# Layer 1 cross-attention: the transposed mask added by eight 32x32 products instead of two 128x128 ones

### What does this kernel compute?

```python
def _L1_xattn_ref(values, keys, query, mask, ...):    # called as (ctx, ctx, layernorm(x), mask, ...)
    v, k, q = ...                                     # projections, split into H = 16 heads of D = 8
    score = jnp.einsum('nqhd,nkhd->nhqk', q, k)
    score = jnp.where(mask == 0, jnp.float32(-1e+20), score)
    attn = jax.nn.softmax(score / jnp.sqrt(jnp.float32(D)), axis=-1)
    out = jnp.einsum('nhqk,nkhd->nqhd', attn, v).reshape(n, lq, H * D)
    return out @ Wo.T + bo
x = x + _L1_xattn_ref(ctx_1024, ctx_1024, _layernorm(x, axis=-1), mask_Bx1xSxS2_ik0, ...)
```

### Which lines change?

The transposed mask is kept a second time with its partitions moved by 32 (partition p of the copy holds partition p+32 of the mask, and the last quarter holds the first), made by two DMAs for each batch. Each bank's mask product becomes four products of a 32x32 identity with 32 partitions of the mask; head 0 uses tiles on the diagonal of the array, head 1 the tiles one column group further, from the moved copy. The scrap output of the row maxima (`junk`) becomes bf16.

```diff
-        junk = [sb(f"junk{u}", [P, KV]) for u in range(2)]
+        junk = [sb(f"junk{u}", [P, KV], BF16) for u in range(2)]
...
+            maskR_b = [sb(f"maskR_b{u}", [P, CPB, S], BF16) for u in range(2)]
...
+                def turn_mask_t(b):
+                    sp.wait_ge(*m.mask_t_ready.after(b + 1))
+                    for lo, hi, to in ((BLK, P, 0), (0, BLK, P - BLK)):
+                        sp.dma_start(maskR_b[b % 2][to:to + hi - lo, :, :], maskT_b[b % 2][lo:hi, :, :])\
+                            .then_inc(m.mask_r_landed[b % 2].sem, 16)
...
                 set_ones(2)
+                if masked:
+                    turn_mask_t(0)
                 move_max(0, 0)
...
                     stack_q(b, 1)
+                    if masked:
+                        turn_mask_t(b - 1)
                     move_max(b - 1, 0)
...
                 move_max(B - 2, 1)
+                if masked:
+                    turn_mask_t(B - 1)
...
                     if p == 0 and j == 0:
                         pe.wait_ge(*m.mask_t_ready.after(b + 1))
-                    for w in range(2):
-                        pe.matmul(st_ps[j][:, w, :], k["ident_bf"], maskT_b[b % 2][:, 2 * j:2 * j + 2, :].rearrange("p c t -> p (c t)"),
-                                  start=True, stop=False)
+                        pe.wait_ge(*landed(m.mask_r_landed, b, 32))
+                    for i in range(P // BLK):
+                        of = slice(BLK * i, BLK * (i + 1))
+                        for w, mask_of in enumerate((maskT_b, maskR_b)):
+                            to = (i + w) % (P // BLK) * BLK
+                            pe.matmul(st_ps[j][to:to + BLK, w, :], k["ident_bf"][of, of],
+                                      mask_of[b % 2][of, 2 * j:2 * j + 2, :].rearrange("p c t -> p (c t)"), start=True, stop=False)
```

More of the change, by code:

```diff
@@ L183, in __init__ @@
         self.mask_landed = [sig("mask_landed_even"), sig("mask_landed_odd")]
+        self.mask_r_landed = [sig("mask_r_landed_even"), sig("mask_r_landed_odd")]
         self.mask_t_landed = [sig("mask_t_landed_even"), sig("mask_t_landed_odd")]
@@ L1330, in pair_attention @@
                 s.before += 16 * (B // 2)
+            for s in m.mask_r_landed:
+                s.before += 32 * (B // 2)
     if biased:
```

### What did one profiled run look like?

How to read it: one execution, slowest core, us unless ns; L and a number is a source line. 1 busy time by engine, 2 the same in 40 slices (tenths; PEclk the granted TensorE clock), 3 DMA queues, 4 the chain that set the end, 5 groups by cost and what they waited for, 6 DMA issues and landing times. The chain is left out here.

```text
span 1713.3 us, 44203 instructions
## 1 busy us (share of the span) xinstructions
PE 1497.1 (87%) x16713; PEld 810.6 (47%) x16764; DVE 1301.8 (76%) x3513; ACT 1030.0 (60%) x2227; POOL 569.6 (33%) x618
## 2 busy tenths in 40 slices
PE   5886999997758999999998799987899887999975
PEld 3632344442423555555555566654566652333333
DVE  4636788884968787878777799857899557899848
ACT  2331666665936575656665399843898532777764
POOL 0206646620110000000001599614899114243200
PEclk9985999998869999999999999998999995999997
DMA  5124333301010000000000000010100003222100
GB/s 171 29 37 129 84 64 83 71 18 38 14 39 2 3 9 9 9 4 8 29 2 3 7 1 0 1 49 8 42 0 0 11 11 81 50 46 45 31 2 25
DMA packets 60284, 54.21 MB, mean 32 GB/s; under 512 B 9610, under 2 KB 52798, under 8 KB 59974
## 3 DMA queue, kind: packets, MB, share of 16 engines
q1 hardware_dynamic: 59238, 51.32, 12.5%
q10 hardware_dynamic: 864, 0.39, 0.1%
HBM read 30.59 MB, written 1.05 MB: 18 GB/s over the span
## 5 line engine op out<-in xcount | busy, mean ns | idle before, releaser
L1928 ACT ACTIVATE probs_l2x<-probs_l2x,nmax_l2x 128x512 f32<-128x512 f32 x256 | 182.7, 715 | 160.8 <-DVE nmax_l2x L1799 160.7
L1799 DVE CUSTOM_DVE_ANT_0 probs_l2x<-s_ps_l2x,mask_b_l2x 128x512 f32<-128x512 f32 x256 | 166.4, 687 | 92.2 <-PE s_ps_l2x L2009 90.7
L1072 DVE CUSTOM_DVE_ANT_0 junk_l1x<-s_ps_l1x,mask_b_l1x 128x512 f32<-128x512 f32 x256 | 166.3, 687 | 50.0 <-PE s_ps_l1x L1273 45.7
L1075 DVE TENSOR_REDUCE nmax_l3x<-s_ps_l3x 128x1 f32<-128x512 f32 x256 | 163.8, 684 | 33.8 <-PE s_ps_l3x L1273 32.1
L1134 ACT ACTIVATE pT_l1x<-st_ps_l1x 128x1024 f32<-128x1024 f32 x128 | 131.2, 1025 | 79.7 <-PE st_ps_l1x L1258 79.3
L1811 DVE STREAM_TRANSPOSE pT_l2x<-probs_l2x 128x512 f32<-128x512 f32 x256 | 166.4, 688 | 0.0
L2009 PE MATMUL s_ps_l2x<-kT_l2x_first,q_l2x 64*32 64x512 f32 x2048 | 144.7, 622 | 16.8 <-DVE nmax_l2x L1799 15.9
L2025 PE MATMUL pv_ps_l2x<-pT_l2x,v_l2x_first 32*64 32x256 f32 x4096 | 122.3, 379 | 2.5 <-issue 2.5
L2620 POOL TENSOR_TENSOR rn_l2a_first<-ssc_l2a_first,consts 128x16 f32<-128x16 f32 x28 | 109.1, 3896 | 20.2 <-DVE ssc_l2a_first L2647 19.9
L2790 ACT ACTIVATE probs_l2a<-minus_s_l2a,nmax_l2a 128x128 f32<-128x128 f32 (+1 forms) x256 | 106.1, 424 | 9.5 <-DVE nmax_l2a L2695 9.5
L2025 PEld LDWEIGHTS pv_ps_l2x<-pT_l2x,v_l2x_first 32*64 32x64 f32 x4096 | 90.0, 131 | 39.2 <-issue 15.3
(11 more groups left out here) (531 smaller groups left out, 3576.5 us busy)
## 6 DMA issues: line engine op xcount, KB each, us to landing
mask_i_l1x<-in_mask SPq DMA_DIRECT2D x8, 512.0 KB, 4.0
maskT_i_l1x<-in_mask_t SPq DMA_DIRECT2D x8, 512.0 KB, 5.0
kT_l1x_first<-parts_l1x_first SPq DMA_DIRECT2D x60, 64.0 KB
kT_l3x_first<-parts_l3x_first SPq DMA_DIRECT2D x60, 64.0 KB
q_l1x<-parts_l1x_first SPq DMA_DIRECT2D x90, 32.0 KB
q_l3x<-parts_l3x_first SPq DMA_DIRECT2D x90, 32.0 KB
ctxT_l0x<-in_ctxT SPq DMA_DIRECT2D x9, 256.0 KB, 3.1
rows_l0x<-in_ctx SPq DMA_DIRECT2D x9, 256.0 KB, 4.0
```

Of the source, the lines that this page charges most:

```text
L1072: dve.tensor_tensor_reduce(out=junk[w][:], in0=s_ps[w][:], in1=mask_b[b % 2][:, j, :], scale=-1.0, scalar=3e38, op0=ALU.add, op1=ALU.min, ...
L1075: dve.tensor_reduce(to, s_ps[w][:], AX.X, ALU.max, negate=True).then_inc(m.s_drained[w].sem, 1)
L1799: dve.tensor_tensor_reduce(out=probs[n % 4][:], in0=s_ps[w][:], in1=mask_b[b % 2][:], scale=-1.0, scalar=3e38, op0=ALU.add, op1=ALU.min, a ...
L1928: act.activation(probs[n % 4][:], probs[n % 4][:], ACT.Exp, bias=nmax[:, b % 2, n:n + 1], scale=-1.0, accum_out=sums[:, r, w, qb:qb + 1]). ...
```

### How long did it take before?

| what | value |
|---|---|
| median time | 1713.63 us |
| the profiled execution: its own time, its span | 1715.15 us, 1713.3 us |
| PE, DVE, ACT, POOL busy over the span | 87%, 76%, 60%, 33% |
| identity times transposed mask (L1245), from 168 to 411 us | 68.1 us busy, mean 383 ns |
| row maxima (L1072), whole stage | 166.3 us busy, mean 687 ns |
| exponentials (L1134), whole stage | 131.2 us busy, mean 1025 ns |

### Did it help?

The kernel needs nearly the same time, 0.48% less.

The changed kernel takes 1709.82 us (median of 6 runs, 1706.98 to 1712.52), the kernel before beside it 1716.05 us (median of 6, 1713.26 to 1719.18). The ratio is 0.9952 with a 95% interval of 0.9937 to 0.9967, which is 8.2 us less, between 5.7 and 10.8 us (the two medians by themselves lie 6.2 us apart, inside that interval).

A forecast was written before the change was run, and what follows sets the result against it. The prediction took TensorE to bound the stage: 22 us from the shorter mask phase, less 4 for VectorE and 1.5 for the copy, about 16.5 us saved, giving 1697 us, range 1688 to 1712 us.

The forecast's parts named there:

- the full clock: Attention stage, 168 to 411 us: TensorE busy 179.3 of 186 and 54.6 of 57 us at the full clock; no clock loss subtracted.
- The phase itself: Mask phase of each half slot: eight products stream together, 0.54 to about 0.37 us, 0.17 us less, 22 us over all.
- I take off 4 us: VectorE in the stage: rises from 80% to about 88% busy, its bunched next-layer work holding TensorE now and then; 4 us.
- The 1.5 us for waiting on the copy: Moved mask copy: two more DMAs per batch, issued well ahead except for batch 0, with 1 to 2 us of waiting allowed.
- The bf16 scrap tile: Scrap output of the row maxima in bf16: counted as nothing, its input being f32 in PSUM.
- The rival that had been given 1768 us: Mask phase: one row group per PSUM bank at a time, four streams, 0.43 us longer, about 1768 us; any slower outcome 0.24.

### Why the kernel gained half of what was predicted

The main cause of the measured 8.2 us is the one that was forecast. Eight 32*32 products on eight different tiles stream together, so the mask phase of a half slot fell from 0.54 to 0.34 us, and the attention stage, from its first exponential to its last, from 241.3 to 234.9 us. TensorE did bound most of the stage before the change: row maxima over half the columns, which relieve VectorE, shortened it by 4.2 us only. What was wrong is the size: the prediction took 22 us off, gave back 4 us for VectorE and 1.5 us for the copy, and came to 16.5 us. Two steps of it failed. It took TensorE as running at the full clock, so that the clock was put at nothing; and it took off 4 us for VectorE, which cost 5.0 us after the first 16 halves alone, with 3.6 us more lost there that nothing in the sum stood for.

- The phase itself, forecast at 0.37 us and 0.17 us less in each of 128 halves. It measured 0.34 us, so 0.20 us less where the engine changes its tiling ahead of the mask in either kernel. The step missed the 52 halves where a 128*128 job precedes the mask. There the tiling was shared before and has to change now, and only 0.10 us is saved (1.02 to 0.92 us from job to scores). The two errors nearly cancel: 20.1 us instead of 22 us. The Trainium skill, "TensorEngine Tiling (Array Packing)", under Key Properties, says that a change of the tiling mode, not of the tile alone, drains TensorE; the trace agrees in so far as the added change costs time, 0.10 us.
- "I take off 4 us" for VectorE was too little. Its share of the time did rise to what was said (128.9 of 150 us between 204 and 354 us, 86%). But two row maxima of 0.61 us each fill 1.22 us of a half slot that shrank from 1.65 to 1.45 us. Other work of VectorE, pieces of 0.3 to 0.8 us for the outputs and the next layer, now often holds back the scores, since each product of the scores waits until VectorE has read its bank: the mean scores phase between 204 and 354 us grew from 0.55 to 0.62 us. With the maxima over half the columns in both kernels, the gain after the first 16 halves rose from 8.8 to 13.8 us. So VectorE cost 5.0 us, and another 3.6 us of the 17.4 us that the shorter phase is worth there did not come even then. TensorE waited for the exponentials in that kernel, 10.0 us between 230 and 350 us, but no run shows that the 3.6 us are theirs.
- The clock was not in the sum at all: TensorE was taken at the full clock. It is the largest miss. In the first 16 halves the kernel lost 2.4 us where the shorter phase is worth 2.8 us, 5.2 us in all; what VectorE and the copy took in these halves is in that number. TensorE ran at 1.2 GHz for about 16 us of the stage, against about 2 us before, and a half slot at that level took 2.53 us where the next one at 2.4 GHz took 1.45 us. With the first batch's mask by full products and the rest as changed, the clock rose early in both of two profiles, and the stage took 232.3 and 232.7 us instead of 234.9 us twice, which bears out 2.2 to 2.6 us of loss against full products in these halves. The total of that kernel was not lower (ratios 0.9964 and 0.9981 to the kernel before), since other layers moved by more.
- The 1.5 us for waiting on the copy did not come as a wait: TensorE waited 0.2 us for it in the profile of the changed kernel (2.1 us with short row maxima). Without the copy, where head 1 reads the unmoved mask, the kernel took 1711.36 us, with the same ratio of 0.9952. Its stage was 1.6 us shorter all the same, at 233.3 us, all of it in the first 16 halves, where the clock rose early, fell back and rose again. Whether that is the copy or chance stays open.
- The bf16 scrap tile changed nothing, as said: 686 ns for a maximum against 687 ns.

In one sum for the stage: 20.1 us, less 5.2 in the first 16 halves, where the late clock is by the trace the main loss, less 5.0 for VectorE after them, less 3.6 left unassigned, is 6.3 us, against 6.4 us measured. It closes because the 5.2 and the 3.6 are what was missing; only the 5.0 us, and 2.2 to 2.6 us in the first 16 halves, come from experiments. The total's 8.2 us (5.7 to 10.8) agrees with that within its interval.

The rival that had been given 1768 us fell. It held that four row groups of one head cannot be in one PSUM bank together. The eight starts lie within 0.03 us, and the scores follow in 0.34 us, one stream and the change of tiling. Since the second stream of the full products cost 0.20 us, four streams one after another would make the phase about 0.94 us, by that estimate. The Trainium skill, "TensorEngine Tiling (Array Packing)", under PSUM Pressure, says that different row tiles cannot access the same PSUM bank simultaneously. Here four row tiles write different partitions of the same bank with no sign of a queue, so for different partitions the measurement decides against it.

Two more things stay open: why the clock rises late with small products, since with full products too it once rose only 8.4 us into the stage (the kernel before with row maxima over half the columns), and whether the stage's later start in the changed kernel (170.8 against 168.2 us, from a lower clock in layer 0) has to do with the change. Of the six profiles with changed code, five start their scores at 146.0 to 147.5 us and one at 141.9 us, while the two of the old code start at 143.2 and 143.5 us. The one at 141.9 us and one at 146.9 us are the same kernel, so chance alone moves this start by 5 us.

### What carries over to other kernels?

Packing small products onto distinct tiles can take a whole stream off a phase (here 0.54 to 0.34 us), but count the neighbours: where the phase before had the same tiling as the old product, the new change of tiling took back half of the gain. When the bounding engine's rhythm shortens, compare the new rhythm with the second engine's work in one period, not its mean share: at 1.22 of 1.45 us extra pieces of work became waits. And look at the granted clock at the start of the stage: with 14 us more at the lower level the first 16 halves came out 2.4 us longer than before, although each phase was shorter.

### What did the runs show of the hardware?

- Eight 32*32 tiles with 512 bf16 columns each start within 0.03 us and take the time of one stream, also where four row groups write different partitions of one PSUM bank.
- A change of tiling ahead of the mask cost 0.10 us more than staying in 128*128, with each of seven kinds of 128*128 job.
- PE stayed at 1.2 GHz while it was shown busy 5.00 of 5.00 us (180 to 185 us) in the changed kernel, in both of its profiles. With 128*128 mask products in the first batch it ran at 2.4 GHz in that window, busy 4.84 and 4.62 of 5 us.
